# Unread TensorE products ahead of waiting items in the last turn of a four-block attention kernel

**Profiler page.** The page is one execution under the profiler, slowest core; times in us unless marked ns, Lnnn a source line. Parts: engine busy times, 40 slices in busy tenths (PEclk is TensorE's granted clock), DMA queues, the critical chain, the costliest instruction groups (busy, mean ns, idle before and its releaser), DMA issues.

```text
span 651.0 us, 13848 instructions
## 1 busy us (share of the span) xinstructions
PE 600.1 (92%) x5474; PEld 476.1 (73%) x5474; DVE 407.4 (63%) x1035; ACT 355.5 (55%) x716; POOL 177.4 (27%) x186
## 2 busy tenths in 40 slices
PE   3898899999999999999999999999999999998765
PEld 3766686769686886779686886779686887777535
DVE  2494557476865677476865677476866677473433
ACT  2443476367545767367646667366636667356242
POOL 4030124023150414223150405223150405123013
PEclk9999899999999999999999999999999999999587
DMA  7300000000000000100000000100010000000001
GB/s 219 81 1 18 2 9 1 18 3 1 2 25 18 1 2 1 41 3 2 1 25 18 2 2 1 42 2 1 2 25 19 1 2 1 17 2 3 0 1 33
DMA packets 18640, 10.48 MB, mean 16 GB/s; under 512 B 3344, under 2 KB 17936, under 8 KB 18576
## 3 DMA queue, kind: packets, MB, share of 16 engines
q1 hardware_dynamic: 18576, 9.58, 5.4%
HBM read 7.48 MB, written 2.10 MB: 15 GB/s over the span
## 4 chain that ended last, share of the span: by engine, by line
PE 86%; DVE 5%; ACT 4%; issue 2%; DMA 1%; POOL 1%; DVEq 0%; SPq 0%
PE ps_big L1195 14%; PE ps_small L1236 8%; PE ps_small L1335 6%; PE ps_big L1268 5%; PE ps_big L1286 5%; PE ps_big L1179 4%; PE ps_big L1227 4%; PE ps_big L1162 4%; PE ps_small L1053 4%; PE ps_big L1335 3%; PE ps_big L1301 3%; PE ps_small L1301 3%; PE ps_big L1215 2%; PE ps_small L1244 2%; PE ps_big L1261 1%
## 5 line engine op out<-in xcount | busy, mean ns | idle before, releaser
L797 DVE TENSOR_REDUCE nmax<-ps_big 128x16 f32<-128x1024 f32 x96 | 114.6, 1222 | 88.1 <-PE ps_big L1268 67.7
L599 ACT ACTIVATE probT<-ps_big 128x1024 f32<-128x1024 f32 x64 | 62.1, 1021 | 89.6 <-PE ps_big L1290 89.6
L499 POOL TENSOR_TENSOR early<-early,rsum 128x1024 f32<-128x1024 f32 x16 | 44.1, 2753 | 160.6 <-DVE rsum L829 160.6
L610 ACT ACTIVATE hT<-ps_big,cols 128x256 f32<-128x256 f32 x128 | 49.4, 482 | 16.2 <-PE ps_big L1195 16.1
L507 POOL TENSOR_TENSOR rstd<-var,half_power 128x4 f32<-128x4 f32 (+1 forms) x26 | 25.2, 968 | 107.7 <-DVE var L853 107.7
L1236 PE MATMUL ps_small<-fold_v,probT 128*128 128x128 f32 x448 | 53.0, 277 | 0.0
L1236 PEld LDWEIGHTS ps_small<-fold_v,probT 128*128 128x128 f32 x448 | 51.1, 192 | 2.3 <-issue 2.3
L627 ACT ACTIVATE pre<-pre,shift,rstd 128x128 f32<-128x128 f32 x92 | 37.9, 484 | 17.9 <-POOL shift L508 17.9
L495 POOL TENSOR_TENSOR rs<-ms,half_power 128x4 f32<-128x4 f32 x8 | 8.1, 1019 | 143.4 <-DVE ms L776 143.4
L1195 PE MATMUL ps_big<-y_hi,up_hi 128*128 128x256 f32 x128 | 39.2, 306 | 1.3 <-DVEq L889 1.2
L828 DVE TENSOR_REDUCE sums<-early 128x16 f32<-128x1024 f32 x32 | 38.0, 1187 | 1.1 <-DVE x L897 1.1
(11 more groups left out here) (264 smaller groups left out, 1408.8 us busy)
## 6 DMA issues: line engine op xcount, KB each, us to landing
x_in<-x SPq DMA_DIRECT2D x8, 256.0 KB, 2.9
out<-pre SPq DMA_DIRECT2D x7, 256.0 KB, 2.4
early<-L_xattn_wk SPq DMA_DIRECT2D x1, 512.0 KB, 3.7
early<-L_xattn_wq SPq DMA_DIRECT2D x1, 512.0 KB, 4.5
early<-L_xattn_wv SPq DMA_DIRECT2D x1, 512.0 KB, 6.9
early<-L_xattn_wo SPq DMA_DIRECT2D x1, 512.0 KB, 8.5
c_in<-ctx SPq DMA_DIRECT2D x8, 64.0 KB, 2.3
m_in<-mask_Bx1x1xS_if SPq DMA_DIRECT2D x8, 64.0 KB, 3.2
```

Of the source, the lines that this page charges most:

```text
L499: pool.tensor_tensor(out=prob[:, g, 1, :].rearrange("p (h k) -> p h k", k=KL), in0=prob[:, g, 1, :].rearrange("p (h k) -> p h k", k=KL), i ...
L599: act.activation(probT[l][:, g, 4 * half:4 * half + 4, :], psum[b.region][:, :].rearrange("p (c q) -> p c q", q=QL), ACT.Exp, scale=scale) ...
L610: last = act.activation(hT[:, g, c, :], psum[b.region][:, c * QL:(c + 1) * QL], ACT.Gelu if l == "1" else ACT.Relu, bias=col(("b1_c%d" if ...
L797: return dve.tensor_reduce(out=nmax[l][:, g, part * HEADS:(part + 1) * HEADS], in_=ps[:, :].rearrange("p (h k) -> p h k", k=KL), op=ALU.ma ...
```

**Timings so far.**

| | before |
|---|---|
| median of 3 runs | 651.37 us |
| the profiled execution, its own time | 652.8 us |
| its span | 651.0 us |
| mean granted TensorE clock | 0.973 of full speed |
| TensorE busy (matmul) | 600.1 us, 92% |
| VectorE / ScalarE / GpSimd busy | 407.4 / 355.5 / 177.4 us |
| the chain that ended last | TensorE 86%, VectorE 5%, ScalarE 4% |
| the last section | from about 590 us to 651 us |

**Task.**

```python
x = _L0(x, ctx)                     # RMS norm, 16 heads, residual
# _L1: causal attention, 16 heads of 8, then
att_h = _layer_norm(att + q); x = gelu(att_h @ W1.T + b1) @ W2.T + b2 + att_h
# _L2: one head
x = softmax(qp @ kp.T) @ vp + q
# _L3: 16 heads of 8
x = layernorm(attention + query, g1, beta1)
ff = relu(x @ w_ff1 + b_ff1) @ w_ff2 + b_ff2
return layernorm(ff + x, g2, beta2)
```

**Change tried.** Thirteen items of idle products.

`idle_N` items are put into the last section's TensorE list. Each waits until the small region that comes next is drained, and runs `IDLE_PRODUCTS[N]` bf16 products of 128 x 128 by 512 columns into it. No semaphore is raised, nobody reads the result, and the region is not used up. In all there are 42 products, 16 of them (12 and 4) ahead of the two transposes of the last norms' rows.

```diff
     "last": {
-        "tensor": ("y1T_1 h1_0 h1_1 f1_0 f1_1 x2T_0 x2T_1 s2_0 s2_1 p2T_0 p2T_1 o2_0 o2_1 q3T_0 s3_0 q3T_1 s3_1 max3_0 st3_0 "
-                   "max3_1 st3_1 pv3_0 pv3_1 at3_0 at3_1 a3T_0 a3T_1 w3_0 w3_1 y3T_0 y3T_1 h3_0 h3_1 f3_0 f3_1"),
+        "tensor": ("idle_0 y1T_1 idle_1 h1_0 h1_1 f1_0 f1_1 x2T_0 idle_2 x2T_1 s2_0 idle_3 s2_1 idle_4 p2T_0 p2T_1 o2_0 o2_1 q3T_0 idle_5 s3_0 q3T_1 idle_6 s3_1 max3_0 idle_7 st3_0 "
+                   "max3_1 idle_8 st3_1 pv3_0 idle_9 pv3_1 at3_0 at3_1 a3T_0 a3T_1 w3_0 w3_1 idle_10 y3T_0 idle_11 y3T_1 idle_12 h3_0 h3_1 f3_0 f3_1"),
...
+IDLE_PRODUCTS = (3, 3, 1, 1, 3, 2, 3, 3, 2, 3, 12, 4, 2)
+IDLE = {"idle_%d" % n: [("idle", n, 0, "idle")] for n in range(len(IDLE_PRODUCTS))}
...
     for name, g, part, t, ring in order:
+        if ring == "idle":
+            region = ("small", used["small"] % BANKS_SMALL)
+            at[(name, g, part, t)] = Burst(region, writes[region], drains[region])
+            continue
...
+                def keep_busy(n):
+
+                    ps, _ = open_(("idle", n, 0))
+                    for _ in range(IDLE_PRODUCTS[n]):
+                        mm(ps[:, 0:SMALL], ident_bf[:, :], causal[:, 0, :].unsqueeze(1).broadcast_to([P, SMALL // KL, KL]),
+                           start=True, stop=True)
```

More of the change, by code:

```diff
@@ L161, in bursts @@
     return [(name, g, part, t, "big" if s in ROOMY[section] and ring == "small" else ring)
-            for s, t in items(section, turn, "tensor") for name, g, part, ring in {**WEIGHTS, **FRONT, **BACK}[s]]
+            for s, t in items(section, turn, "tensor") for name, g, part, ring in {**WEIGHTS, **FRONT, **BACK, **IDLE}[s]]
 class Burst:
@@ L1367, in input_T @@
                     transpose_tiles(("xnT", g, 0), lambda t: xn[:, g, t, :])
-                named = {"wvT": values_weights_T, "wvo_0": lambda: fold_values_weights(0), "wvo_1": lambda: fold_values_weights(1),
+                named = {**{name: (lambda n=n: keep_busy(n)) for n, name in enumerate(IDLE)},
+                         "wvT": values_weights_T, "wvo_0": lambda: fold_values_weights(0), "wvo_1": lambda: fold_values_weights(1),
                          "l1_wT": l1_weights_T, "l12_w": l12_weights, "l3_small_t": l3_small_T, "l3_b": l3_wq_wk,
```

**After the run.** Faster: a run takes 0.6% less time than it did.

The changed kernel took 648.0 us (median of 5 runs, 646.27 to 649.5) against 651.45 us before; the ratio is 0.994, with a 95% interval of 0.9922 to 0.9958. That is 3.45 us, or 0.5%, where 6.3 us were forecast. Timed once more it gave 648.31 against 651.87 us, ratio 0.9952 (0.9928 to 0.9975).

What follows compares the result with a forecast made beforehand. The prediction took the last turn to be held back by TensorE's waits and its fallen clock. Holding the clock up saves 7.1 us, overhang costs 0.8: 651.4 - 7.1 + 0.8 = 645.1 us, range 642.8 to 650.0.

Steps and rivals of the forecast that it cites:

- two slow stretches: Last turn, TensorE's clock below 2.4 GHz from about 602.7 to 623.2 and 633.5 to 640.3 us; together 7.1 us to gain.
- score stretch: First slow stretch, 20.4 us long: score products save 4.4 us at full clock, short transposes perhaps 0.5 more.
- its deduction: Charge against the gain for items starting later behind idle products: 0.1 us at each of eight tight places, 0.8.
- second stretch: Later slow stretch: 24 up products fall from 5.46 to 2.9 us; first down item then waits, so 2.2 taken.
- overhang: An item whose wait was shorter than its idle products starts later; eight tight places in the last turn, 0.8 us charged.
- the first fall: Clock drop at about 602.7 us; might still come, with only two idle products between second block's rows and its softmax.
- way to the other side: First fall comes anyway, half-clock products overhang about 0.5 us at seven waits, second fall may stay: 654.5 us; slower 0.07.

**Why the forecast was right in its mechanism and too large in its size.**

**That the products hold the clock up: right, and this is the cause of the gain.** The forecast had TensorE's clock at 1.2 GHz for 20 and 7 us of the last section, and the 42 unread products were to keep it at 2.4. In both profiles of the changed kernel the granted clock is 1.00 in all of the last section up to TensorE's end. Twelve of the thirteen items with their products took 0.9916 of the kernel before (0.9892 to 0.9941, 5.5 us less); the same twelve without any product took 0.9999 (0.998 to 1.0018), each beside the kernel before on one chip. The Trainium skill, "TensorE: Matmul & The Clock Gate", section "What's actually happening", has only two levels, half and full, set by how busy TensorE was of late; the traces agree, with 0.50 and 1.00 and nothing else.

**What the two slow stretches are worth: right for the profiled pair.** The forecast had 4.9 us for the score stretch and 2.2 for the up products, 7.1 together. Measured from trace to trace they gave 5.34 and 1.98. That the first size came so near is in part luck. The forecast let the TensorE work on the path shrink by 37%, and the largest pieces of it halved: a score block took 0.86 us where it had taken 1.71. Against that, the path then waited 3.5 us for VectorE's maxima in place of 2.5, and idle products stood on it with 1.2 us. With 1.37 us lost at the head of the section, TensorE ended 5.95 us sooner, counted from the section's first transposes, where the forecast had 6.3 after its deduction. With only the last three items in place the second stretch was gone and the first stayed, and TensorE ended 2.0 us sooner than in the profile of the unchanged kernel with the same first stretch; with only the first ten it was the other way round, and TensorE ended 1.9 us later than with all.

**That the profiled execution stands for the timed ones: wrong, and this is the step that made the forecast gain too large, 6.3 us where 3.45 were measured.** The whole sum was taken from one execution with a mean clock of 0.973. In 77 timed runs of the kernel before the clock was 0.968 to 0.983, its median 0.979, and only 3 were below 0.973. The lower level is half speed, so from 0.973 to 0.979 there are 0.006 x 651 x 2 = 7.8 us less of it. The two stretches gave 5.34 + 1.98 us for 27.3 us at that level, 0.27 us for each, so a usual run of before had about 2.1 us less to gain: 5.95 - 2.1 = 3.9 us. The 7 of 12 runs of the changed kernel that kept a mean clock of 0.996 have a median of 647.74 us, 3.7 and 4.1 us under the two medians of before (651.45 and 651.87); over all runs it was 3.45 and 3.56. The 2.1 us are an estimate. A straight line through the 77 runs supports the price, with 0.26 us for each us at the lower level, but two profiles of the unchanged kernel, 3.4 us apart at that level, differ by only 0.47 us at TensorE's end. The mean clock also counts stretches near the kernel's start and behind TensorE's end, so it is not shown that all 7.8 us lie in the last section. And the profiled execution of the changed kernel was the fastest of its 12 runs: of the 3.1 us by which the profiled pair differs more than the medians, 1.35 are the kernel before above its median and 1.73 the changed one below its own. The same section of the Trainium skill says that the watching of TensorE's activity is not restarted by a kernel, so that the point of transition differs between runs of one kernel; two profiles of the unchanged kernel agree: the clock fell 11.5 us after the last section's first transposes in one and 14.7 us in the other, and stayed down for 20.5 and 17.1 us.

**That the idle products fit into the waits, at 0.8 us of overhang: wrong at the first two items.** The forecast compared product times with waits, and forgot that an idle item waits for something itself: a drained region. The first one opened the region that the transposes just ahead had filled. It waited 1.0 us for VectorE, and then it, the second sequence's transposes and three more products ran where the up products could have begun: they began 1.3 us later, and the down products behind them 1.37 us later. This alone is more than the 0.8 us that were charged for the whole section. The last three items fitted: block 3's up products began 39.80 us after the section's first transposes with them and without. The two items on the path in the score stretch (0.43 and 0.75 us) were not tried apart; what they cost is inside the 5.34 us. With the first item taken out the kernel took 645.74 us against 648.31 for the whole change on the same chip, with overlapping intervals. Of these 2.6 us the traces show 0.86 as the shorter path, and the three runs of the whole change on that chip that kept the clock (646.66 us) lie 0.9 above. The remainder goes with the clock, which was 0.994 to 0.996 in all 7 runs without the item and 0.983 to 0.989 in 5 of the 12 with it; whether the item costs clock or this is chance was not tried.

**That the first fall might come all the same: not seen, and open.** The forecast's way to the other side was that the clock falls despite the products and they then overhang. Neither of the two profiled executions of the whole change has a fall in the last section. In 5 of its 12 runs the mean clock was below 0.990, at a median of 649.55 us against 647.74 in the other seven, about 1.8 us more, but none of the five was profiled. Four of them, at 0.988 and 0.989, could have had their fall near the kernel's start: two other profiles here have 6.8 us more at the lower level there, which takes 0.005 off the mean. The fifth, at 0.983, lost more than that. No run reached the 654.5 us that the forecast gave this case (seven overhangs of 0.5 us on 651.4 are 654.9).

**What nobody had named.** Part of the whole change's gain may not need products. All thirteen items emptied of them took 0.9968 of the kernel before (0.9949 to 0.9986), with 64 columns in place of 512 it was 0.9965 (0.9944 to 0.9986), against 0.9952 (0.9928 to 0.9975) for the whole change; without the first item the empty ones gave 0.9999 (0.998 to 1.0018). These intervals touch. So the first item's wait, a pure delay, seems to bring 1 to 2 us: with it alone the ratio was 0.9982 (0.9963 to 1.0001), and 9 of 12 runs had a clock of 0.983, against 2 of 12 runs of the unchanged kernel beside it. That it works by moving the work, so that the clock is low for a shorter time, fits all of these clocks, but it was not shown directly. With full products in the other twelve items the same first item costs time instead, 0.86 us in the traces.

**What to carry to other kernels.**

Where the profile shows TensorE's clock at the lower level in a part that consists of waits, unread products inside the waits can keep it up: here 5.5 us of 652 in the best arrangement. Look at which region such products open: an item that has to wait for its own region ends up behind the work that it was to precede. Here it helped to leave that item out; a region that is surely free was not tried. And before you price a clock stretch from one profile, look at the granted clock of all the runs: if it scatters, the profile is one draw, and the gain is to be reckoned from the median draw.

**What was not expected of the hardware.**

- The clock fell with TensorE hardly idle. In the profile of before it fell at about 602.7 us, when the longest wait in the 3 us ahead of it was 0.43 us and TensorE was busy for 0.57, 0.98 and 0.61 of three microseconds. It had stayed up through waits of 1.06 and 0.83 us between 590 and 593 us.
- It then stayed down for 20.5 us while TensorE was busy for about 80% of the time (16.79 of these 20.48 us), and rose behind three microseconds that were busy throughout.
- Forty-two products of 64 columns did no more than none at all (0.9965 and 0.9968). With 512 columns the clock stayed up through the last section in all three profiles with all of them or all but the first item's.
- The start of the last section, which the change does not touch, lay between 590.67 and 594.56 us over the eleven profiles, and nothing here explains that scatter. One and the same kernel took 648.4 to 655.9 us over 77 runs, so even with 10 or 12 runs of each kernel a difference of 0.8 us (the last three items alone) or 1.4 us (the first wait alone) was not resolved.
